# Attention's value products issued in pairs, and the experts' bias tables loaded one expert at a time

### What is the reference?

```python
# first attention: 16 heads of 16, ALiBi
scores = jnp.einsum('bqhd,bkhd->bhqk', q, k) / math.sqrt(head_dim)
scores = scores + slopes[None, :, None, None] * bias[None, None]
probs = jax.nn.softmax(scores, axis=-1)
out = jnp.einsum('bhqk,bkhd->bqhd', probs, v).reshape(B, L, D)
...
# last feed-forward: one shared expert and the top 2 of 8 routed ones
sh = jax.nn.gelu(flat @ sw1 + sb1, approximate=False)
shared_out = (sh @ sw2 + sb2) / N_SHARED
h1 = jax.nn.gelu(jnp.einsum('td,edh->teh', flat, rw1) + rb1[None], approximate=False)
expert_out = jnp.einsum('teh,ehd->ted', h1, rw2) + rb2[None]
mixed = jnp.einsum('ted,te->td', expert_out, weights)
```

### Which lines change?

A quad's four value products were issued singly, those of key tiles 0 and 1 at u = 4 and 6, those of tiles 2 and 3 in the next quad at u = 0 and 2. They are now issued two behind one another, tiles 0 and 1 at u = 5, tiles 2 and 3 at u = 1 of the next quad. The two broadcast loads of the bias tables (2,048 KB and 1,024 KB) are cut by expert into eight of 256 KB and eight of 128 KB; a pair of them follows the token loads of each of the seven pairs of tiles from the fifth on, and one pair comes after them.

```diff
-                    if u in (0, 2) and not (first and q == 0):
-                        pv(t - 1, (q - 1) % NQ, KT - 2 + u // 2, False)
-                    elif u in (4, 6):
-                        if u == 4 and q == 0:
+                    if u == 1 and not (first and q == 0):
+                        for kt in range(KT - 2, KT):
+                            pv(t - 1, (q - 1) % NQ, kt, False)
+                    elif u == 5:
+                        if q == 0:
                             pe.wait_ge(free["v"], 2 * b + 1)
-                        if u == 4 and q == 2:
+                        if q == 2:
                             pe.wait_ge(free["v"], 2 * b + 2)
-                        pv(t, q, u // 2 - 2, first and q == 0)
+                        for kt in range(2):
+                            pv(t, q, kt, first and q == 0)
...
-        sp.dma_start(b1[:, 0:E1, :], a["rb1"].to_broadcast((P, E1, F1))).then_inc(tables_in, 16)
-        sp.dma_start(b2[:, 0:E1, :], a["rb2"].to_broadcast((P, E1, D))).then_inc(tables_in, 16)
-        with sp.Fori(TT // GROUP // 2, R0P - 1) as p:
+        def table_load(e):
+            sp.dma_start(b1[:, bass.ds(e, 1), :], a["rb1"][:, bass.ds(e, 1), :].to_broadcast((P, 1, F1))).then_inc(tables_in, 16)
+            sp.dma_start(b2[:, bass.ds(e, 1), :], a["rb2"][:, bass.ds(e, 1), :].to_broadcast((P, 1, D))).then_inc(tables_in, 16)
+
+        first = TT // GROUP // 2
+        assert R0P - 1 - first == E1 - 1
+        with sp.Fori(first, R0P - 1) as p:
             loads(p, False, False, 0)
+            table_load(p - first)
+        table_load(E1 - 1)
...
-                dve.wait_ge(tables_in, 32)
+                dve.wait_ge(tables_in, 32 * E1)
```

### What did one profiled run look like?

The page is one execution under the profiler, slowest core; times in us unless marked ns, Lnnn a source line. Parts: engine busy times, 40 slices in busy tenths (PEclk is TensorE's granted clock), DMA queues, the critical chain, the costliest instruction groups (busy, mean ns, idle before and its releaser), DMA issues. The chain is left out here.

```text
span 1298.0 us, 24101 instructions
## 1 busy us (share of the span) xinstructions
PE 1155.9 (89%) x6708; PEld 789.1 (61%) x6709; DVE 795.8 (61%) x1995; ACT 573.7 (44%) x897; POOL 488.6 (38%) x463
## 2 busy tenths in 40 slices
PE   4989999999999984799999996769999999999991
PEld 3555555555555543688888875446666666666661
DVE  5777877787777832688888874623444444444466
ACT  3267666666667671233222222213333333333346
POOL 5054545445454354333333110477122222222265
PEclk8599999999999996899999998889999999999996
DMA  9765777969779663432222011573112222222274
GB/s 176 98 110 119 148 143 128 142 129 135 134 124 164 120 166 118 150 88 90 80 86 74 26 51 61 179 268 130 37 54 65 65 65 65 65 65 64 68 255 161
DMA packets 82909, 144.89 MB, mean 112 GB/s; under 512 B 13280, under 2 KB 44128, under 8 KB 82416
## 3 DMA queue, kind: packets, MB, share of 16 engines
q1 hardware_dynamic: 68656, 97.99, 36.8%
q0 software_dynamic: 14208, 46.36, 10.7%
HBM read 66.04 MB, written 44.44 MB: 85 GB/s over the span
## 5 line engine op out<-in xcount | busy, mean ns | idle before, releaser
L630 DVE TENSOR_REDUCE mx<-ps_ring 128x1 f32<-128x512 f32 x512 | 325.5, 685 | 75.6 <-PE ps_ring L486 70.6
L586 ACT ACTIVATE probs<-ps_sc 128x1024 f32<-128x1024 f32 x256 | 255.5, 1025 | 137.9 <-PE ps_sc L464 92.7
L486 PE MATMUL ps_ring<-km,qm 48*128 48x512 f32 x512 | 203.7, 475 | 15.1 <-DVE mx L630 7.2
L1733 PE MATMUL ps_y<-expert_w,hT 128*128 (+1 forms) x832 | 198.7, 382 | 3.7 <-ACT hT L1792 3.7
L1717 PE MATMUL ps_up<-expert_w,xT 128*128 (+1 forms) x416 | 198.4, 600 | 4.0 <-ACT xT L1780 4.0
L379 POOL TENSOR_TENSOR probs<-probs,near_exp 128x512 f32<-128x512 f32 x96 | 122.9, 1281 | 147.9 <-ACT probs L586 147.9
L464 PE MATMUL ps_sc<-qs,ks 64*128 64x256 f32 x1024 | 169.1, 307 | 8.6 <-DMA qs<-mneg 4.9
L486 PEld LDWEIGHTS ps_ring<-km,qm 48*128 48x128 f32 x512 | 98.1, 193 | 128.8 <-DVE mx L630 77.3
L1674 POOL DMA_INDIRECT routed_scratch<-yrow,dest x72 | 69.1, 959 | 258.8 <-DVE dest L1921 196.3
L1733 PEld LDWEIGHTS ps_y<-expert_w,hT 128*128 128x128 f32 x832 | 151.2, 192 | 21.1 <-ACT hT L1792 4.2
L1792 ACT COPY hT<-ps_h 128x512 f32<-128x512 f32 x104 | 60.9, 586 | 181.9 <-PE ps_h L1725 181.9
(11 more groups left out here) (237 smaller groups left out, 1705.3 us busy)
## 6 DMA issues: line engine op xcount, KB each, us to landing
slots_scratch<-blank POOLq DMA_DIRECT2D x24, 387.0 KB, 4.3
xrow<-slots_scratch SPq DMA_DIRECT2D x72, 129.0 KB, 2.1
qs<-qkhi SPq DMA_DIRECT2D x64, 128.0 KB, 5.5
ks<-qkhi SPq DMA_DIRECT2D x64, 128.0 KB, 6.3
o_scratch<-oT SPq DMA_DIRECT2D x32, 256.0 KB, 3.4
expert_w<-in_rw_dram POOLq DMA_DIRECT2D x16, 512.0 KB, 4.8
xS<-in_xT_dram SPq DMA_DIRECT2D x8, 512.0 KB, 3.2
xT<-in_xT_dram SPq DMA_DIRECT2D x8, 512.0 KB, 4.1
```

The lines of the kernel that those rows point to most:

```text
L486: pe.matmul(ps_ring[:, bank, :], qm[side(e):side(e) + SUB + HD, 2 * q + jj, P * qt:P * qt + P], km[side(e):side(e) + SUB + HD, 2 * q + jj, ...
L586: act.activation(probs[:, kt, f, :], ps_sc[:, 2 * f:2 * f + 2, :].rearrange("p a b -> p (a b)"), ACT.Exp).then_inc(exp_done, 1)
L630: dve.tensor_reduce(mx[:, q % 2, c:c + 1], ps_ring[:, bank, :], AX.X, ALU.max, negate=True).then_inc(mx_done, 1)
L1733: m = pe.matmul(ps_y[:, par, 0:D], hT[:, c, :], w2[:, e, c, :], start=c == 0, stop=c == FC - 1)
```

### How fast was the old version?

| | before |
|---|---|
| median of 3 runs | 1307.12 us (1305.77 to 1308.45) |
| profiled execution | 1299.67 us, span 1298.0 us |
| TensorE busy | 1155.9 us, 89% |
| VectorE busy | 795.8 us, 61% |
| ScalarE busy | 573.7 us, 44% |
| GpSimd busy | 488.6 us, 38% |

### Did it help?

Change in run time: +5.2%.

| | before | after |
|---|---|---|
| median, 6 runs each | 1305.93 us (1301.46 to 1308.45) | 1374.59 us (1369.97 to 1383.87) |
| ratio, 95% interval | | 1.0523 (1.0488 to 1.0558) |
| profiled execution | 1299.67 us, span 1298.0 us | 1375.89 us, span 1374.2 us |
| start to the last value product | 486.7 us | 569.9 us |
| from there to the experts' first transpose | 330.8 us | 336.7 us |

The change is slower by 69 us; 10 us were forecast. In the profiled executions attention is 83 us longer, the middle phase 6 us, and the experts are 13 us shorter. Some 10 of the 83 us lie ahead of the first value product, which starts at 54.0 us before and 63.6 us after; in an execution with the change of the tables alone it started at 61.3 us, so most of these 10 us vary from one execution to another.

A forecast was written before the change was run, and what follows sets the result against it. TensorE was taken as nearly always at work in attention, VectorE close behind, tied by three PSUM banks; what matters is how long TensorE produces no maximum. 25 - 6 - 9 = +10 us on 1307 gave 1317 us, likely 1294 to 1335.

The forecast's parts named there:

- The direction and the mechanism: Attention: paired value products plus a projection outlast the three-bank ring, VectorE runs dry, the gap isn't made up; slower 0.65.
- the size of this term: Attention, pairs ahead of projections: 0.9 us lost each, four times in seven batches, +25 us.
- the prediction's terms for attention: Attention: +25 us for pairs ahead of projections, -6 us for fill saved by back-to-back products over 64 pairs.
- The stretches that it counted: Attention, pairs ahead of projections at (1,1), (2,1), (2,5), (1,5): about 6.8 us before, 7.7 after.
- the table wait: Experts: TensorE waited 8.21 us behind the tables' 3 MB, then ran at a lower clock, about 3 us more.
- The saving of 0.1 us a pair: Attention: back-to-back value products may save 0.1 us of fill a pair, 64 pairs, -6 us.
- The tables: Experts: bias table loads spread out behind token loads, 11 us less some new small waits, -9 us.
- The other side: Attention: VectorE's slack absorbs the bursts and both parts gain, 1292 us; chance of faster 0.27.

### Why was the prediction wrong?

The main cause of the 69 us: two value products issued one behind the other, a pair, keep TensorE away from scores and row maxima for longer than VectorE and ScalarE have work left. Three PSUM banks of maxima, the ring, hold at most 3 x 0.685 = 2.06 us for VectorE, and two units of scores at most 2 x 1.03 = 2.06 us for ScalarE; when one such pair began, at 287.89 us of the trace after, 1.3 and 0.8 us were left. Both run dry at a pair, with a projection behind it or without. TensorE then waits for them in the units between pairs (a unit: one set of scores and two row maxima), and with too little work there its clock falls, so that about 25 of 64 pairs take 3.0 to 3.6 us instead of 1.92 (the slow pairs). With the change of the tables alone the kernel took 1297.4 us, with both changes 1374.6 us: the pairs cost 77 us.

- *The direction and the mechanism held.* The prediction said that a pair with a projection behind it outlasts the ring, that VectorE runs dry, and that the gap isn't made up. The trace after has it, at that same pair: 3.45 us from its start to the next maximum, VectorE idle for 2.67 us before it, 7.97 us from its start to that of the next pair.
- *The step that failed is the size of this term: 0.9 us, four times a batch in seven batches, +25 us.* It counted only the stretches with a projection, put the others at nothing, and counted VectorE alone. With the clock held at 1.00 by added work a batch took 61.35 us against 55.3 before: +6 us, where the prediction's terms for attention come to 4 x 0.9 - 8 x 0.1 = +2.8 us.
  - The stretches that it counted lost somewhat less than forecast. Taken from the first maximum behind a pair to the first behind the next, at the same units before, and less what slow pairs took beyond 1.92 us, the four that end in a pair with a projection went from 30.0 to 32.7 us (means of the third to the seventh batch, from the traces before and after). That is 7.5 to 8.2 us for one, where 6.8 to 7.7 had been estimated.
  - The four others went from 25.3 to 28.9 us, 0.9 us each, and had been put at nothing. A pair alone takes 1.85 us to the next instruction, VectorE starts 2.39 us after it began, and it had stood idle for 1.08 us, ScalarE for 1.82 us.
  - ScalarE starves by itself as well. In the last two quads (groups of four heads) of the last batch, which have neither maxima nor projections, 19.1 us became 28.1 us, and ScalarE's four waits for scores there are 9.3 us; in the run with projections moved away from pairs, which leaves these two quads as they are, they took 23.5 us at a granted clock of 0.96. The whole last batch, from its first exponential to the last value product, went from 44.1 to 54.0 us.
  - With the projections moved away from three of the four pairs the kernel still took 1349.9 us, 52 us above the change of the tables alone.
- *A term was missing: the clock in attention.* The prediction charged the lower clock to the table wait alone. After the change the granted clock of a batch is 0.90 to 0.95, and 0.53 to 0.57 within slow pairs, mostly the lower level, 1.2 GHz. Computing scores twice in the units between pairs brought it back to 1.00 and the kernel from 1374.6 to 1343.5 us: 31 us are the clock's, and 25 slow pairs at 1.4 us more each come to 35 us. The rival, that a pair's 16 matmuls of 32 columns in a row lower the clock by themselves, fell with that run, since the pairs were unchanged and nearly all took 1.92 us. The Trainium skill, "TensorE: Matmul & The Clock Gate", section "A second HAM failure mode: psum-queue depth-cycling", tells of a bf16 kernel in which short idle times between groups of matmuls that cycle through PSUM banks make the clock swing between its two levels; the trace agrees that it swings, with 0.57, 1.00 and 0.53 in three pairs that follow one another.
- *The saving of 0.1 us a pair was right*: 2 x 0.99 - 1.85 = 0.13 us. It is small beside what it costs to be away.
- *The tables were right.* -9 us were forecast; with the tables' change alone the kernel took 1297.4 us against 1306.6, 9 us less (ratio 0.9943, 0.9916 to 0.9970). TensorE's wait of 8.21 us for a token load and the slow products behind it are gone, and the small loads bring no new wait.
- *The other side, VectorE's slack absorbing the bursts*, did not come about, though VectorE's total work is far below the batch (43.5 of 55.3 us). Slack over a batch is of no use for a burst that is longer than the store.

The sum as measured: pairs +77 us (31 of them back when the clock is held, 46 left), tables -9 us, +68 us against the 1306.6 us of before measured beside these runs, and 68.7 us against the 1305.9 us of the table of times. How the 46 us divide between VectorE and ScalarE isn't settled: with maxima of 419 instead of 678 ns the pairs still cost 30 us, but there ScalarE had become the longest wait and part of the clock's loss remained. GpSimd is no rival: the value products waited for it for 2.2 us in all, and 1.5 us before. The 6 us of the middle phase are no part of the change: it took 330.8 us in the profiled execution before, but 336.0 us with the tables' change alone and 338.0 us with the kernel before and shorter maxima, neither of which touches it.

### What carries over to other kernels?

Where one engine feeds others through a few buffers, look at the longest stretch in which it produces nothing for them, and compare it with the number of buffers times the consumer's time for one (three row maxima of 0.68 us, two units of scores of 1.03 us here), which is the most that can be in store; do so for each consumer, and for each stretch, not only for the longest. Interleaving long matmul groups with short ones is worth more here than the 0.13 us that joining two of them saves. And where TensorE is made to wait often, price the clock as well: here two fifths of the pairs' cost came back once the clock was held.

### What did the runs show of the hardware?

- More work made the kernel faster: with value products in pairs, about 84 score matmuls more in each batch, put where TensorE has too little to do, held the granted clock at 1.00 instead of 0.90 to 0.95 and took 31 us off 1374.6 us.
- Halving the elements of a row maximum by reading every second one from PSUM took it from 678 to 419 ns, not to half.
